# First group's spectra in two pieces, and four other moves in the order of a fused convolution and graph kernel

**Trace summary.** How to read it: one execution, slowest core, us unless ns; L and a number is a source line. 1 busy time by engine, 2 the same in 40 slices (tenths; PEclk the granted TensorE clock), 3 DMA queues, 4 the chain that set the end, 5 groups by cost and what they waited for, 6 DMA issues and landing times.

```text
span 283.1 us, 4030 instructions; the slowest of 8 cores (280.4 to 283.1 us)
## 1 busy us (share of the span) xinstructions
PE 262.4 (93%) x1454; PEld 228.6 (81%) x1454; DVE 194.9 (69%) x416; ACT 146.7 (52%) x261; POOL 74.9 (26%) x94
## 2 busy tenths in 40 slices
PE   8599999999999999879999899999999999999940
PEld 8499999997888888857888688888888888888930
DVE  2855566543538765935855789677999859974993
ACT  2467777775347655425747242846433672224352
POOL 2131111101658443100000026100092100560462
PEclk9999999999999999999999999999999999999975
DMA  5764444103777361275400130310500300012004
GB/s 109 233 164 135 130 133 130 37 2 93 230 228 234 137 216 42 82 182 150 131 18 0 14 136 0 93 57 0 141 12 0 111 2 0 1 38 76 1 0 148
DMA packets 17784, 25.82 MB, mean 91 GB/s; under 512 B 1892, under 2 KB 11748, under 8 KB 17764
## 3 DMA queue, kind: packets, MB, share of 16 engines
q1 hardware_dynamic: 17764, 25.57, 30.7%
HBM read 19.27 MB, written 6.29 MB: 90 GB/s over the span
## 4 chain that ended last, share of the span: by engine, by line
PE 76%; DVE 7%; DMA 6%; ACT 4%; POOL 2%; issue 2%; SPq 2%; POOLq 0%; DVEq 0%; ACTq 0%
PE gl_gate L1357 26%; PE gl_work L1357 13%; PE gl_gate L1395 10%; PE gl_work L395 6%; PE gl_work L410 4%; PE gl_work L1395 3%; PE gl_gate L395 3%; PE gl_gate L385 3%; DMA tr_x<-xT 2%; DMA gl_spectra_in<-products_f 2%; PE gl_work L385 2%; PE gl_work L1432 1%; DVE gl_x L1311 1%; DMA products_f<-yf_out 1%; POOL gl_n L793 1%
## 5 line engine op out<-in xcount | busy, mean ns | idle before, releaser
L812 POOL TENSOR_TENSOR gl_rstd<-gl_moments,gl_eps 128x4 f32<-128x4 f32 (+1 forms) x5 | 2.1, 429 | 95.5 <-DVE gl_moments L1246 95.5
L650 POOL TENSOR_TENSOR hf_low<-spectra,hf_high 128x512 fp32r<-128x512 f32 x14 | 19.3, 1383 | 26.6 <-ACT hf_high L833 26.5
L395 PE MATMUL gl_work<-tr_tap_dft,tr_taps 128*128 128x224 f32 x96 | 21.3, 357 | 2.7 <-DMA tr_taps<-taps 2.7
L395 PEld LDWEIGHTS gl_work<-tr_tap_dft,tr_taps 128*128 128x128 f32 x96 | 17.2, 189 | 3.8 <-DMA tr_taps<-taps 2.9
L287 POOL TENSOR_TENSOR tr_x_low<-tr_x,tr_x_high 128x512 fp32r<-128x512 f32 x8 | 10.4, 1299 | 37.4 <-ACT tr_x_high L294 37.4
L1357 PE MATMUL gl_gate<-gl_xc_high,w_ih_high 128*128 128x512 f32 (+1 forms) x46 | 17.6, 382 | 0.9 <-DVE gl_xc_low L1130 0.9
L328 DVE TENSOR_TENSOR taps_spectrum_low<-gl_work,taps_spectrum_high 128x448 fp32r<-128x448 f32 x24 | 15.0, 625 | 4.7 <-ACT taps_spectrum_high L299 3.3
L1357 PE MATMUL gl_gate<-x_high,w_hh_high 128*128 128x512 f32 (+1 forms) x46 | 17.9, 388 | 0.0
L1357 PE MATMUL gl_gate<-gl_nmp_high,w_ih_high 128*128 128x512 f32 (+1 forms) x46 | 17.8, 386 | 0.0
L833 ACT ACTIVATE hf_high<-spectra 128x512 fp32r<-128x512 f32 x14 | 8.8, 631 | 17.0 <-PE gl_gate L1395 17.0
L1357 PE MATMUL gl_gate<-x_low,w_hh_high 128*128 128x512 f32 (+1 forms) x46 | 17.6, 382 | 0.0
(11 more groups left out here) (304 smaller groups left out, 821.2 us busy)
## 6 DMA issues: line engine op xcount, KB each, us to landing
products_f<-yf_out SPq DMA_DIRECT2D x16, 256.0 KB, 2.3
gl_spectra_in<-products_f SPq DMA_DIRECT2D x8, 512.0 KB, 4.4
tr_taps<-taps SPq DMA_DIRECT2D x6, 640.0 KB, 4.4
tr_x<-xT SPq DMA_DIRECT2D x8, 256.0 KB, 4.8
x<-xT SPq DMA_DIRECT2D x4, 512.0 KB, 4.1
w_ih_raw<-w_ihT SPq DMA_DIRECT2D x4, 384.0 KB, 3.7
out<-gl_res SPq DMA_DIRECT2D x3, 512.0 KB, 3.4
adj<-adjT SPq DMA_DIRECT2D x4, 256.0 KB, 4.0
```

The source lines that it names most:

```text
L395: mm = nc.tensor.matmul(transformed(g)[:, rows], taps_in[q % 2][:, g - groups(q)[0], k * P:(k + 1) * P], tdft[:], start=True, stop=True)
L650: engine.tensor_tensor(hf[f % 2][1], spectra[:, :, 2 * f:2 * f + 2, :], hf[f % 2][0].bitcast(F32), ALU.subtract).then_inc(done, 1)
```

**Timings so far.**

| what | before |
|---|---|
| median of 3 runs (lowest to highest) | 285.98 us (284.91 to 286.74) |
| the profiled execution: time, span of its slowest core | 284.94 us, 283.1 us |
| PE, DVE, ACT, POOL busy in that span | 93%, 69%, 52%, 26% |
| spans of the 8 cores | 280.4 to 283.1 us |
| granted clock of TensorE, die medians | 0.987 and 0.988 |
| chain that ended last, by engine | PE 76%, DVE 7%, DMA 6%, ACT 4% |

**Task.**

```python
h = relu(bn(conv1d(x.T, conv1_w, pad=0)))            # 1 tap
h = bn(conv1d(h, conv2_w, pad=8))                    # 17 taps along the nodes
x_conv = relu(h + x.T).T
s = x @ w_se.T + b_se                                # 3 channels
A = exp(-(squared distances of the rows of s))       # mask is all ones
x_nmp = A @ relu(x @ w_msg.T + b_msg)
gi = concat([x_conv, x_nmp]) @ w_ih.T + b_ih         # 3 * 256 wide: r, z, n
gh = x @ w_hh.T + b_hh
r = sigmoid(gi_r + gh_r); z = sigmoid(gi_z + gh_z)
x = layernorm(x + (1 - z) * tanh(gi_n + r * gh_n) + z * x)
x = layernorm(x + adj @ (x @ w_l1) + b_l1)
```

**Patch.** It does five things. Group 0's spectra come in four loads of 256 KB in place of two of 512 KB, one load for each half and each of the two window blocks, and high part, low part and back transform each follow by such pieces. GpSimd spreads group 1's distance lines only after VectorE has made that group's message sums. In the reset gate of groups 1 to 3 the neighbours' terms are added ahead of those of the convolved rows. The message matmuls of groups 2 and 3 wait for `x2` bank by bank, two items each, in place of all four. With the loads go semaphores of their own, and the later groups count from zero. No arithmetic is added or left out.

```diff
--- before.py
+++ after.py
@@ -601,6 +601,8 @@
         s_turned_in = sem("se_lines_copied")
         s_x = [sem(f"x_loaded_{i}") for i in range(2)]
         s_yf = [sem(f"spectra_loaded_{j}") for j in range(2)]
+        s_yf_first = [[sem(f"first_spectra_loaded_{j}_{v}") for v in range(WINDOWS)] for j in range(2)]
+        s_yfh_first, s_yfl_first = sem("first_spectra_high"), sem("first_spectra_low")
         s_adj = sem("adj_loaded")
         s_adjo = sem("adj_o_loaded")
         S = {}
@@ -668,9 +670,16 @@
 
             def load_spectra(m, j):
 
-                wait(sp, S["yf_low"], 2 * (m - 1) + j + 1)
+                if m == 1:
+                    sp.wait_ge(s_yfl_first, WINDOWS * (j + 1))
+                elif m > 1:
+                    sp.wait_ge(S["yf_low"], 2 * (m - 2) + j + 1)
                 spectrum = products_f[bass.ts(2 * m + j, 2)].rearrange("b (v w) f r o -> (w f r) (b v) o", v=WINDOWS)
-                sp.dma_start(yf[j][:], spectrum).then_inc(s_yf[j], 16)
+                if m == 0:
+                    for v in range(WINDOWS):
+                        sp.dma_start(yf[j][:, v::WINDOWS, :], spectrum[:, v::WINDOWS, :]).then_inc(s_yf_first[j][v], 16)
+                else:
+                    sp.dma_start(yf[j][:], spectrum).then_inc(s_yf[j], 16)
 
             rows.sync(sp)
             sp.wait_ge(rows.s_f, KT * PAIRS)
@@ -776,6 +785,7 @@
             pool.memset(minus_half[:], -0.5).then_inc(s_init, 1)
             pool.memset(eps[:], EPS).then_inc(s_init, 1)
             pool.wait_ge(s_init, 2)
+            pool.wait_ge(S["msg_sum"], 2 * KT)
             spread_lines(1)
 
             def step(g, i, now, ahead, behind, last):
@@ -861,7 +871,7 @@
                     act.activation(nmpp[m % 2][0][:, k, :], nmp[k][:], ACT.Copy).then_inc(S["nmp_high"], 1)
 
             def spectra_high(m, j):
-                act.wait_ge(s_yf[j], 16 * (m + 1))
+                act.wait_ge(s_yf[j], 16 * m)
 
                 if j == 0:
                     wait(act, S["pe_yf"], 2 * m - 1)
@@ -869,6 +879,12 @@
                     wait(act, S["pe_yf"], 2 * m)
                     wait(act, S["pe_z"], KT * (m - 1))
                 act.activation(yf_parts(m, j)[0], yf[j][:], ACT.Copy).then_inc(S["yf_high"], 1)
+
+            def first_spectra_high(j):
+
+                for v in range(WINDOWS):
+                    act.wait_ge(s_yf_first[j][v], 16)
+                    act.activation(yf_parts(0, j)[0][:, v::WINDOWS, :], yf[j][:, v::WINDOWS, :], ACT.Copy).then_inc(s_yfh_first, 1)
 
             def conv_nodes(m, j):
                 act.wait_ge(S["pe_yf"], 2 * m + j + 1)
@@ -924,8 +940,8 @@
                     exponentials(0)
                     x_high(1)
             neighbours_high(0)
-            spectra_high(0, 0)
-            spectra_high(0, 1)
+            first_spectra_high(0)
+            first_spectra_high(1)
             conv_nodes(0, 0)
             conv_nodes(0, 1)
             spectra_high(1, 0)
@@ -1130,9 +1146,17 @@
                 dve.tensor_tensor(xcp[m % 2][1][:], xc[:], xcp[m % 2][0][:].bitcast(F32), ALU.subtract).then_inc(S["xc_low"], 1)
 
             def spectra_low(m, j):
-                dve.wait_ge(S["yf_high"], 2 * m + j + 1)
+                dve.wait_ge(S["yf_high"], 2 * (m - 1) + j + 1)
                 high, low = yf_parts(m, j)
                 dve.tensor_tensor(low, yf[j][:], high.bitcast(F32), ALU.subtract).then_inc(S["yf_low"], 1)
+
+            def first_spectra_low(j):
+
+                high, low = yf_parts(0, j)
+                for v in range(WINDOWS):
+                    dve.wait_ge(s_yfh_first, WINDOWS * j + v + 1)
+                    dve.tensor_tensor(low[:, v::WINDOWS, :], yf[j][:, v::WINDOWS, :], high[:, v::WINDOWS, :].bitcast(F32),
+                                      ALU.subtract).then_inc(s_yfl_first, 1)
 
             def conv_sums(m):
 
@@ -1189,8 +1213,8 @@
             x_low(1)
             neighbours_low(0)
             message_sums(1)
-            spectra_low(0, 0)
-            spectra_low(0, 1)
+            first_spectra_low(0)
+            first_spectra_low(1)
             conv_sums(0)
             spectra_low(1, 0)
             conv_low(0)
@@ -1408,6 +1432,8 @@
             def message(m):
                 pe.wait_ge(S["x_low"], m + 1)
                 for b in range(GB):
+                    if m >= 2 and b % 2 == 0:
+                        pe.wait_ge(S["x2"], GB * (m - 2) + b + 2)
                     to = msg_banks(m)[b // 2][:, (b % 2) * D:(b % 2 + 1) * D]
                     mm = products(to, [([p[:, k, b * P:(b + 1) * P] for p in xp[m % 2]], [p[:, k, :] for p in w_msg]) for k in range(KT)])
                 mm.then_inc(S["pe_msg"], 1)
@@ -1418,10 +1444,15 @@
                 nc.tensor.matmul(work[2][:], turned[:, (m * GB) // SE_HALF, :], spread[:], start=True, stop=True).then_inc(S["pe_dist"], 1)
 
             def transform_back(m, j):
-                pe.wait_ge(S["yf_low"], 2 * m + j + 1)
                 parts = [p.rearrange("r (b w) o -> r w b o", w=WINDOWS) for p in yf_parts(m, j)]
-                products(conv_banks(m)[j][:].rearrange("p (b o) -> p b o", b=2),
-                         [([p[:, v, :] for p in inv], [p[:, v] for p in parts]) for v in range(WINDOWS)]).then_inc(S["pe_yf"], 1)
+                if m > 0:
+                    pe.wait_ge(S["yf_low"], 2 * (m - 1) + j + 1)
+                for v in range(WINDOWS):
+                    if m == 0:
+                        pe.wait_ge(s_yfl_first, WINDOWS * j + v + 1)
+                    mm = products(conv_banks(m)[j][:].rearrange("p (b o) -> p b o", b=2), [([p[:, v, :] for p in inv], [p[:, v] for p in parts])],
+                                  first=v == 0, last=v == WINDOWS - 1)
+                mm.then_inc(S["pe_yf"], 1)
 
             def turn_conv(m):
 
@@ -1505,14 +1536,13 @@
                     if g > 0:
                         products(bank_, x_terms(i, k), last=False)
                     if k == 0:
-
-                        pe.wait_ge(S["xc_low"], g + 1)
-                    mm = products(bank_, conv_terms(i, k), first=False, last=g == 0)
-                    if k == 0:
                         pe.wait_ge(S["nmp_low"], KT * (g + 1))
                     if g > 0:
-                        mm = products(bank_, neighbour_terms(i, k), first=False)
-                    mm.then_inc(S["pe_r"], 1)
+                        products(bank_, neighbour_terms(i, k), first=False, last=False)
+                    if k == 0:
+
+                        pe.wait_ge(S["xc_low"], g + 1)
+                    products(bank_, conv_terms(i, k), first=False).then_inc(S["pe_r"], 1)
 
                 def gate_hn(k):
                     if k == 1:
@@ -1628,7 +1658,6 @@
                     gate_in(0)
                     gate_z(0)
                 if ahead and g >= 1:
-                    pe.wait_ge(S["x2"], GB * g)
                     message(g + 1)
                 if now:
                     gate_r(1)
```

**After the run.** Change in run time: -1.1%.

The changed kernel takes 282.78 us (median of 4 runs, 282.51 to 283.23) against 285.82 us for the kernel before (4 runs, 284.91 to 286.74): a ratio of 0.989, 95% interval 0.9852 to 0.9928. Timed again in ten more runs it is 284.18 us against 287.0 us, 0.9919 (0.989 to 0.9948). So it is faster by about 1%, somewhere near 2.3 to 3 us. The profiled execution took 282.92 us, with a span of 281.1 us on its slowest core, core 3 as before.

The account below looks back on a forecast made before the run. TensorE, busy 93% of the span, was taken to bound the kernel. Gains of 0.7 + 1.4 + 0.9 + 0.5 = 3.5 us, less 0.5 us taken back, left 3.0 us: 283.0 us, range 281.7 to 285.2 us.

Parts of the forecast that it names:

- Moving GpSimd's spreading of the second group's distance lines: Before the first neighbour sums: VectorE's adjacency split no longer slowed, TensorE gains about 0.7 us, loads start as much earlier.
- The first spectra in pieces: First group's back transforms: TensorE starts on the first piece; of 1.9 us waiting some 0.5 stays, gain 1.4 us.
- The neighbours' terms ahead of the convolved rows': Reset gate: neighbours' terms, already split, cover TensorE's 0.9 us wait for the convolved rows' low part in full.
- The messages waiting for two items of x2: Message matmuls: waits by bank recover about 0.5 us of the 0.6 us TensorE spends in two waits for x2.
- Give-back by later waits: Later waits on VectorE and ScalarE, whose work doesn't shrink, take back some 0.5 us.
- The warned-of way to slower: First spectra: four loads pay latency in turn, TensorE waits some 5 us more, about 289 us; slower by over 1%: 0.06.

**Why the prediction was right.**

The forecast was 283.0 us with a range of 281.7 to 285.2 us; the change measured 282.78 us, 3.0 us less, and 0.9919 of the kernel before (2.3 us less) when timed again. The direction and the kind of cause were right: no matmul went, TensorE's idle time did. That the first timing met the forecast to 0.2 us is luck, for the parts below add up to about 2.3 us.

**Main cause.** Two places carry the gain. From the last multiplication of the second stage to the first group's transposes the median core went from 16.0 to 14.5 us (14.9 us in a second trace), because GpSimd's spreading no longer delays the loads (0.7 us) and because the spectra come in pieces (how much of it is not settled, see below). In the second group the stretch from its first transposes to its row transposes, which holds the reset gate, went from 13.46 to 12.30 us, on all eight cores alike, because the gate's late operand is now added last. Together that is 2.3 to 2.7 us; about 0.3 us is taken back on average by a later load.

**Moving GpSimd's spreading of the second group's distance lines, forecast 0.7 us.** Right, and in the main for the stated reason. VectorE's split of the adjacency took 1.41 us beside GpSimd's spreading and 0.69 us without; with the spreading alone put back it took 1.41 us again, TensorE's wait of 0.8 us returned, and the first loads were issued 0.7 us later. The split was the one held up, by 0.72 us; the spreading had started 0.39 us before it. The profile had booked that wait as issue, yet another engine caused it.

**The first spectra in pieces, forecast 1.4 us.** The direction was right, the size was not: this is the term that was mis-sized. The forecast took it that the same megabyte lands at the same time in four loads as in two. From the first issue to the start of the last split, four loads took 7.25 us on average and two 6.32 us. The 1.65 us won behind the landing (3.07 us in place of 4.72 us from the last split to the transposes) were thus cut to about 0.6 us, and to nothing on cores whose data came early, since TensorE had other work until then. The wait that stayed was 0.8 us in the profiled execution, not 0.5. The warned-of way to slower, in which each load pays half its latency after the one before, didn't come: the loads overlapped. What came in turn was their issue, about 0.5 us each on the one queue: the last of four was issued 1.0 us later than the second of two, and from there to the landing both took the same, 5.34 and 5.39 us. With the two whole loads put back alone, the stretch up to the transposes was 14.9 us on the median core, within the 14.5 to 15.2 us of the kernels with pieces, so the 0.6 us is a sum of two averages and not measured as a whole.

**The neighbours' terms ahead of the convolved rows', forecast 0.9 us.** It was 1.16 us in its stretch on every core. The profile books 0.9 us of it as a wait, but from the last matmul before that wait to the first behind it 1.24 us pass where neighbours are 0.23 us apart, and the next one comes 0.1 us late. With this part alone the kernel before gained about 0.8 us (0.9972, interval 0.994 to 1.0004).

**The messages waiting for two items of x2 (VectorE's norm of the group behind) at a time in place of four, forecast 0.5 us.** With this undone the second group's stretch up to the next distances was 0.16 us longer at its shortest (16.60 against 16.44 us) and the third group's not at all. TensorE starts the messages earlier and then waits up to 0.4 us for VectorE's sums of those messages, which end a chain that the change doesn't shorten.

**Give-back by later waits, forecast 0.5 us.** It exists and has a name. After the new gate order TensorE is 2.3 us ahead at the second group's row transposes on the profiled core (162.56 us before, 160.25 us after) and only 1.85 us ahead at the next distances (179.18 and 177.33 us). The chain there, after the change:

```profile
159.69 4.57 DMA x<-xT
...
164.28 1.07 ACT x_high L849
...
165.37 1.22 DVE x_low L1142
...
175.18 0.61 DVE a L1112
...
175.83 1.66 PE gl_work L1381 x6
```

The issue of that load and the high part behind it, before the change:

```profile
160.85 0.37 SPq L663 DMA_DIRECT2D x<-xT  x1
```

```profile
164.45 1.06 ACT L839 ACTIVATE x_high<-x 128x1024 fp32r<-128x1024 f32 x1 [1.00 <-DMA x<-xT]
```

The load is issued when VectorE is done with the old x, 159.69 us against 160.85 us before, so it gained only 1.16 us. Its landing now ends a wait of VectorE that was not there before. In every kernel, before and after, the load is issued 11.74 to 11.75 us behind the second group's transposes, so the new gate order doesn't move it. The traces of all cores show what that costs: with the new gate order and the new message waits the stretch up to the third group's distances was 16.44 to 16.51 us where the load landed within 4.0 us of its issue, and beyond that it grew with the load, to 17.08 us on the profiled core (4.57 us) and 17.99 us at most (5.46 us). In the kernel before it was 16.60 to 16.62 us on all eight, with loads of 3.6 to 4.5 us, and with the old gate order alone put back two loads of 5.2 us cost 0.1 and 0.2 us. On average over the cores 0.3 us is taken back.

So the errors of the sum offset each other only in part: the pieces and the message waits were put too high by some 0.8 and 0.3 us, and the gate and the give-back erred the other way by about 0.25 us each. What the two timings of the whole change differ by, some 0.7 us, is within their intervals, and no stretch shows it. How much of the pieces' 0.6 us reaches the time of the slowest core stays open: undoing them alone cost 0.0025 of the kernel before against the second timing, within both intervals.

**What to carry to other kernels.**

A wait booked as issue can belong to an engine that the waiter never names: look for the instruction of the usual producer that is longer than its twins, and for what ran beside it. When a load is split so that work can start on its first piece, count the landing of the last piece anew: more loads shorten what comes behind it, but here each took 0.5 us to issue, and the landing came 0.9 us later. Reordering terms so that the late operand comes last was worth its whole wait in place, but ask which load or other engine sets the next meeting point, for that engine has not become faster.

One place is left as it was. In the second group VectorE's gate operations of 128x512 on the profiled core take 1.22, 1.23 and 1.41 us while GpSimd works on x2 and spreads the next distance lines, where the same lines took 0.69 us each 12 us earlier without it. They lie in the chain that ends TensorE's wait of 0.4 us for the message sums. No run moved that work, so what it would win is not shown.

```profile
158.24 0.69 DVE L1258 SCALAR_TENSOR_TENSOR gl_u<-gl_zg,gl_u 128x512 f32<-128x512 f32 x1
...
170.77 1.23 DVE L1258 SCALAR_TENSOR_TENSOR gl_u<-gl_zg,gl_u 128x512 f32<-128x512 f32 x1
```

```profile
167.73 3.71 POOL L803 TENSOR_TENSOR gl_x2b<-gl_x,bl 128x256 f32<-128x256 f32 x4 [2.82 <-DVE gl_x L1335]
```

**What the runs showed of the hardware.**

VectorE and GpSimd can hold each other up. The same split of 128x512 took 0.69 us alone and 1.41 us when it started 0.39 us into a spreading of 1.25 us. After the change the spreading meets the first piece's low part on the profiled core, which takes 1.00 us where its three twins take 0.69 us, and TensorE had other work then:

```profile
122.42 1.00 DVE L1158 TENSOR_TENSOR gl_yf_low<-gl_spectra_in,gl_yf_high 128x512 fp32r<-128x512 f32 x1 [0.72 <-ACT gl_yf_high L887]
124.49 0.69 DVE L1158 TENSOR_TENSOR gl_yf_low<-gl_spectra_in,gl_yf_high 128x512 fp32r<-128x512 f32 x1 [1.08 <-ACT gl_yf_high L887]
```

Which of the two is held up goes by which started first. In the 40 core traces with the spreading moved it took 1.04 us wherever no subtraction of VectorE was running when it started, also where one began during it, and that one then took 1.00 to 1.54 us. Where a subtraction was already running, it ended in its 0.68 to 0.69 us and the spreading took 1.36 to 1.57 us. The Trainium skill, page "SBUF — State Buffer", section "SBUF: two separate sides", says that the port pair these two share is an exclusive lock, so that the one that starts second waits for the whole instruction of the other. The traces agree roughly: had the split waited for the spreading's end at 114.97 us and then taken its 0.69 us, it would have ended at 115.66 us; it ended at 115.52 us.

The time of a load of the same bytes varied among cores by more than 2 us: from the first issue to the last split, 5.32 to 7.90 us in two loads and 5.65 to 9.26 us in four. The metric is the slowest core, so part of what the stretch up to the first group's transposes wins depends on that draw.
